# Relative attention: the scratch laid out by partition, the shifted read as one run, the scores written in place

## The chip, the cores and the metric

The program runs on the 8 cores of one Trainium2 chip. Each core executes the same instructions on the same amount of data, without exchanging anything with the others; it computes all eight sequences of the first stages (with its own sequence first) and its own sequence alone in the later ones. The metric is the device time of the slowest core, in microseconds. Of the kernel before, the median of three runs is 2863.41 us, from 2854.82 to 2896.49.

## The reference, cut to what matters

The whole program is four attention layers and four feed-forward layers, each with a residual and a layer norm. The change touches the first one alone, an attention with relative positions over 8 sequences of 512 tokens, 16 heads of 8 channels:

```python
content_score = jnp.einsum('bhsp,bhtp->bhst', q + u, k)
pos_score = jnp.einsum('bhsp,htp->bhst', q + v, pos)
pos_score = _relative_shift(pos_score)
score = (content_score + pos_score) / jnp.sqrt(jnp.float32(P))
weights = jax.nn.softmax(score, axis=-1)
out = jnp.einsum('bhst,bhtp->bhsp', weights, val)

def _relative_shift(x):
    b, h, s, _ = x.shape
    x = jnp.pad(x, ((0, 0), (0, 0), (0, 0), (1, 0)))
    x = x.reshape(b, h, s + 1, s)
    return x[:, :, 1:, :].reshape(b, h, s, s)
```

The shift moves every row of the position scores by one column more than the row above it. So partition p of a tile needs its columns from another offset than partition p + 1.

## The kernel before, in words

One sequence and head is called a head here: 8 x 16 = 128 heads, numbered g, each with 512 rows of scores in four tiles t of 128 rows (P = 128, S = 512, TB = 4).

The shift goes through DRAM. For each tile TensorE makes a window of WIN = 640 columns of position scores (`position`, two matmuls into `p_ps`), ScalarE copies it to `pc` (`keep`), and once the four tiles of a head are there, ScalarE issues one DMA that writes them to a scratch in DRAM (`write`, `rows`). SyncE issues the DMA that reads them back (`read`, `slanted`): in `slanted` the step from one partition to the next is 639 elements where the row is 640 long, so each partition starts one column earlier, and the tile that arrives in `rel` is the shifted one. In the scratch tile t stands first and partition p second, so that the write is 512 runs of 2560 bytes and the read 512 runs of 2048 bytes.

VectorE adds the content scores from `c_ps` to `rel`, writes the sum to `s` and keeps the smallest value of each row in `ntop` (`score`). ScalarE makes the exponentials `ex` from `s` (`exps`), TensorE transposes them (`turn`), VectorE copies the transposed tiles to `et` (`turned`), and after each fourth head TensorE multiplies them by the values (`values`).

The order is written out by hand: each engine runs its own loop over steps i, in which it scores head i + 1, turns head i, makes the window of head i + 5 (AHEAD = 5) and writes head i + 4. The scratch has 5 places, `pc` 3 (KEPT), `rel` 3 (RINGS), `ex` 3 (EXS). Semaphores hold the engines together: a read waits for its write to land (`out_done`) and for the scores of the head that had this place of `rel` three heads ago (`s_ready`); a score waits for the content matmul (`c_ready`), at its first tile for the read (`rel_ready`), and for the exponential that last used its tile of `s` (`ex_ready`). SyncE's queue holds only these 128 reads; the 128 writes stand in ScalarE's queue between its activations. Both queues run on the same 16 DMA engines.

Of the kernel before, what the change touches and what calls it, by code (L numbers as in the profile page):

```python
# [8 lines left out]
ALU = mybir.AluOpType  # L9
ACT = mybir.ActivationFunctionType  # L10
# [5 lines left out]
P = 128  # L16
B, S = 8, 512
# [3 lines left out]
TB = S // P  # L21
# [11 lines left out]
def places(nc, tag):  # L33

    def sb(name, shape, dt=F32):
        return nc.alloc_sbuf_tensor(f"{tag}_{name}", shape, dt)

    def ps(name, shape, dt=F32):
        return nc.alloc_psum_tensor(f"{tag}_{name}_psum", shape, dt)

    def sem(name):
        return nc.alloc_semaphore(f"{tag}_{name}")
    return sb, ps, sem
# [666 lines left out]
AHEAD = 5  # L710
RINGS = 3
KEPT = 3
WIN = S + P
EXS = 3
# [39 lines left out]
def relative_attention(nc, m, tag, a, scratch, shared_consts):  # L754
# [5 lines left out]
    with nc.cleanup_on_exit():  # L760
        sb, ps, sem = places(nc, tag)
# [11 lines left out]
        with nc.cleanup_on_exit():  # L773
# [8 lines left out]
            with nc.Block() as block:  # L782
                @block.sync
                def _(sp):
                    for dst, src in consts:
                        sp.dma_start(dst[:], a[src]).then_inc(loaded, 16)
                    for dst, src in late[:3]:
                        sp.dma_start(dst[:], a[src]).then_inc(rest_loaded, 16)
# [44 lines left out]
        own_k = [sb(f"own_k{u}", [P, S], F16) for u in range(OWNS)]  # L833
        vals = [sb(f"vals{u}", [P, TB, (H + 1) * VC]) for u in range(2)]
        pc = [sb(f"pc{u}", [P, TB, WIN]) for u in range(KEPT)]
        rel = [sb(f"rel{u}", [P, TB, S]) for u in range(RINGS)]
        s = [sb(f"s{t}", [P, S]) for t in range(TB)]
        ex = [[sb(f"ex{u}{t}", [P, S]) for t in range(TB)] for u in range(EXS)]
        et = [[sb(f"et{c}{t}", [P, S]) for t in range(TB)] for c in range(MEMBERS)]
        ntop = sb("ntop", [P, 2, TB])  # L840
# [4 lines left out]
        c_ps, t_ps = ([ps(f"{n}ps{u}", [P, S]) for u in range(2)] for n in ("c", "t"))  # L845
# [6 lines left out]
            rec_ready, on_ready, x_ready = (sem(n) for n in names)  # L852
        out_done = [sem(f"out_done{u}") for u in range(AHEAD)]
        rel_ready = [sem(f"rel_ready{u}") for u in range(RINGS)]
        rows = [scratch[u].rearrange("(t p c) -> p t c", p=P, c=WIN) for u in range(AHEAD)]
        slanted = [bass.AP(scratch[u].tensor, P - 1, [[WIN - 1, P], [P * WIN, TB], [1, S]]) for u in range(AHEAD)]
        sums_of = lambda u: vals[u][:].rearrange("p t (h c) -> p t h c", c=VC)
        at = lambda b: slice(b * S, (b + 1) * S)
        head_of = lambda g: (g // H, (g % H) // MEMBERS, g % MEMBERS)
# [1 line left out]
        with nc.Block() as block:  # L861
# [49 lines left out]
            @block.sync  # L911
            def _(sp):
                def read(g):
                    sp.wait_ge(out_done[g % AHEAD], 16 * (g // AHEAD + 1))
                    if g >= RINGS:
                        sp.wait_ge(s_ready, TB * (g - RINGS + 1))
                    sp.dma_start(rel[g % RINGS][:], slanted[g % AHEAD]).then_inc(rel_ready[g % RINGS], 16)

                sp.wait_ge(zeroed, KEPT + GROUPS + 2)
                for g in range(HEADS):  # L920
                    read(g)
                for u in range(RINGS):
                    sp.wait_ge(rel_ready[u], 16 * ((HEADS - u + RINGS - 1) // RINGS))
# [80 lines left out]
            @block.scalar  # L1004
            def _(act):
                def full_of(operand, scale, bias, end):
                    n = operand_at[operand]
                    if n >= 2:
                        act.wait_ge(split_ready, n - 1)
                    ins = nc.scalar.activation(full[n % 2][:], m_ps[:], ACT.Identity, bias=bias, scale=scale)  # L1010
                    ins.then_inc(full_ready, 1)
                    if end:
                        act.wait_ge(full_ready, n + 1)
                        act.sem_inc(used, 1)

                def shared(job):
                    kind, n = job[0], job_at[job]
                    if kind in ("q", "k", "sum"):
                        act.wait_ge(made, n + 1)
                    if kind == "q":  # L1020
                        full_of(("qu", *job[1:]), -inv_scale, bqu[:, job[2]:job[2] + 1], False)
                        full_of(("qv", *job[1:]), -inv_scale, bqv[:, job[2]:job[2] + 1], True)
                    elif kind == "k":
                        full_of(job, 1.0, bk(job[2]), True)
                    elif kind == "sum":
                        nc.scalar.activation(lnd[:], m_ps[:], ACT.Ln).then_inc(used, 1)
                        act.wait_ge(used, n + 1)
                        if job[1] >= 1:
                            act.wait_ge(on_ready, job[1])
                        nc.scalar.activation(rec[:], lnd[:], ACT.Exp, scale=-1.0).then_inc(rec_ready, 1)  # L1030

                def exps(g, t):
                    act.wait_ge(s_ready, TB * g + t + 1)
                    if t == 0 and g >= EXS:
                        act.wait_ge(t_ready, TB * (g - EXS + 1))
                    nc.scalar.activation(ex[g % EXS][t][:], s[t][:], ACT.Exp, scale=-1.0, bias=ntop[:, g % 2, t:t + 1]).then_inc(ex_ready, 1)  # L1036

                def keep(g, t):
                    act.wait_ge(p_ready, TB * g + t + 1)
                    if t == 0 and g >= KEPT:  # L1040
                        act.wait_ge(out_done[(g - KEPT) % AHEAD], 16 * ((g - KEPT) // AHEAD + 1))
                    first_col = S - P * (t + 1)
                    nc.scalar.activation(pc[g % KEPT][:, t, :], p_ps[:, first_col:first_col + WIN], ACT.Copy).then_inc(pc_ready, 1)  # L1043

                def write(g):
                    act.wait_ge(pc_ready, TB * (g + 1))
                    if g >= AHEAD:
                        act.wait_ge(rel_ready[(g - AHEAD) % RINGS], 16 * ((g - AHEAD) // RINGS + 1))
                    act.dma_start(rows[g % AHEAD], pc[g % KEPT][:]).then_inc(out_done[g % AHEAD], 16)

                act.wait_ge(zeroed, KEPT + GROUPS + 2)
                act.wait_ge(rest_loaded, REST)
                nc.scalar.preload_act_table_set(LN_EXP)
                for i in range(first, last + 1):
                    if i >= MEMBERS + 1 and i % MEMBERS == 1 and i <= HEADS + 1:
                        group = i // MEMBERS - 1
                        act.wait_ge(pv_ready, TB * (group + 1))
                        if group >= 2:
                            act.wait_ge(on_ready, group - 1)
                        nc.scalar.activation(osb[group % 2][:], o_ps[:], ACT.Copy).then_inc(osb_ready, 1)  # L1060
                    for t in range(TB):
                        if 0 <= i + 1 < HEADS:
                            exps(i + 1, t)
                        if t == 0 and 0 <= i + AHEAD - 1 < HEADS:
                            write(i + AHEAD - 1)
                        if i > first and 0 <= i + AHEAD < HEADS:
                            keep(i + AHEAD, t)
                    for job in steps.get(i, ()):
                        shared(job)

            @block.vector
            def _(dve):
                def score(g, t):
                    dve.wait_ge(c_ready, TB * g + t + 1)
                    if t == 0:
                        dve.wait_ge(rel_ready[g % RINGS], 16 * (g // RINGS + 1))
                    if g >= 1:
                        dve.wait_ge(ex_ready, TB * (g - 1) + t + 1)
                    nc.vector.tensor_tensor_reduce(s[t][:], c_ps[t % 2][:], rel[g % RINGS][:, t, :], 1.0, 3.0e38, ALU.add, ALU.min,  # L1079
                                                   ntop[:, g % 2, t:t + 1]).then_inc(s_ready, 1)  # L1080

                def turned(g, k):
# [1118 lines left out]
def model(nc, a):  # L2201
# [13 lines left out]
    def of(prefix):  # L2215
        return {name[len(prefix):]: ap for name, ap in a.items() if name.startswith(prefix)}

    relative_attention(nc, m, "l0a", of("L0_attn_"), scratch, shared_consts)
    m.zt = nc.alloc_sbuf_tensor("model_zt", [P, T], F32)
    m.kept = nc.alloc_sbuf_tensor("model_kept", [P, OWN * S], F32)  # L2220
# [129 lines left out]
```

## Time and profile before

| what | value |
|---|---|
| median of three runs | 2863.41 us (2854.82 to 2896.49) |
| the profiled execution's own time | 2845.15 us |
| its span, on the slowest core (core 1) | 2843.3 us |
| spans of the 8 cores | 2811.6 to 2843.3 us |
| busy share of the span: PE, DVE, ACT, POOL | 77%, 67%, 62%, 45% |
| DMA moved over the span | 377.42 MB, mean 133 GB/s |
| DMA issues of the change: writes and reads of the scratch | 128 and 128, 1280 KB and 1024 KB each |
| their median times from issue to landing | 10.3 us and 9.9 us |

The page cuts the span in 40 slices of 71 us. In the slices 2 to 14, the DMA engines are busy to 90% or more and move about 300 GB/s; that is the attention with the scratch. Behind it they move less than 100 GB/s. The busy shares of the table mix all stages; what counts for this change is read from the first 1060 us.

### The profile page before, as it was taken

To read this page: it belongs to the slowest core of one execution; us is meant where nothing else is said; L and a number is where in the kernel's file an instruction comes from. 1 tells how busy PE (TensorE), PEld (TensorE's weight loads), DVE (VectorE), ACT (ScalarE), POOL (GpSimd) and SP (SyncE) were. 2 spreads that over 40 slices of the span, in tenths; PEclk is the share of its full clock that TensorE was granted. 3 is DMA by queue.
4 is the path that set the end of the run, shared out by engine and by line. 5 is a ranking of instruction groups with operands and counts; after the bars stand their busy time and mean duration, and the time that the engine had idled before them with its cause. 6 is when DMAs were issued, how large, how long until landed. Compare 5 with 4: busy or idle time off the path is not lost. (4 is left out here: it accounts for less than half of the span.)

```text
span 2843.3 us, 49684 instructions; the slowest of 8 cores (2811.6 to 2843.3 us)
## 1 busy us (share of the span) xinstructions
PE 2180.5 (77%) x17330; PEld 1265.0 (44%) x17330; DVE 1909.4 (67%) x3203; ACT 1753.0 (62%) x3536; POOL 1289.8 (45%) x837
## 2 busy tenths in 40 slices
PE   3788888788878877577777777695988889798855
PEld 1444444444444432344444444373655546465532
DVE  2667677666767674299999999324856758576641
ACT  2778777777777755466666676333756656465512
POOL 3454454444445313288888888101432425233220
PEclk7899999999999998799999999796999989898966
DMA  4999999999999970111111100202222222213100
GB/s 137 285 315 299 303 316 307 294 308 305 294 301 320 291 242 3 24 25 14 27 13 28 13 13 2 55 18 84 57 81 67 72 68 67 71 48 88 31 6 19
DMA packets 191108, 377.42 MB, mean 133 GB/s; under 512 B 19718, under 2 KB 38028, under 8 KB 188940
## 3 DMA queue, kind: packets, MB, share of 16 engines
q1 hardware_dynamic: 121836, 203.76, 27.0%
q10 hardware_dynamic: 69024, 170.48, 18.1%
q8 instruction: 140, 2.29, 0.3%
q14 instruction: 108, 0.88, 0.1%
HBM read 161.84 MB, written 168.03 MB: 116 GB/s over the span
## 5 line engine op out<-in xcount | busy, mean ns | idle before, releaser
L673 POOL TENSOR_TENSOR l1a_prob<-l1a_ex,l1a_rec 128x1024 f32<-128x1024 f32 x256 | 514.8, 2011 | 104.8 <-ACT l1a_rec L641 103.8
L1079 DVE CUSTOM_DVE_ANT_0 l0a_s<-l0a_cps_psum,l0a_rel 128x512 f32<-128x512 f32 x512 | 350.6, 685 | 284.1 <-PE l0a_cps_psum L945 150.0
L1043 ACT ACTIVATE l0a_pc<-l0a_pps_psum 128x640 f32<-128x640 f32 x512 | 358.3, 700 | 160.2 <-PE l0a_pps_psum L935 159.2
L1036 ACT ACTIVATE l0a_ex<-l0a_s,l0a_ntop 128x512 f32<-128x512 f32 x512 | 365.8, 715 | 93.2 <-DVE l0a_ntop L1079 90.2
L1086 DVE COPY l0a_et<-l0a_tps_psum 128x512 f32<-128x512 f32 x512 | 352.8, 690 | 46.6 <-PE l0a_tps_psum L953 44.1
L633 ACT ACTIVATE l1a_ex<-l1a_s_psum 128x1024 f32<-128x1024 f32 x256 | 262.7, 1027 | 194.6 <-PE l1a_s_psum L567 194.3
L604 DVE TENSOR_REDUCE l1a_top<-l1a_s_psum 128x128 bf16<-128x1024 f32 x256 | 310.4, 1213 | 26.0 <-PE l1a_s_psum L560 26.0
L953 PE MATMUL l0a_tps_psum<-model_ident,l0a_ex 128*128 128x128 f32 x2048 | 318.6, 280 | 3.5 <-DVE l0a_et L1086 2.8
L880 POOL TENSOR_SCALAR l0a_high<-l0a_x,l0a_marks 128x512 f16<-128x512 f32 x96 | 150.0, 1563 | 372.6 <-ACT l0a_x L1010 372.6
L611 DVE TENSOR_REDUCE l1a_total<-l1a_ex 128x128 f32<-128x1024 f32 x256 | 309.0, 1207 | 2.4 <-ACT l1a_ex L633 2.4
L567 PE MATMUL l1a_s_psum<-l1a_top,l1a_minus 128*128 128x512 bf16 x512 | 156.5, 388 | 160.4 <-DVE l1a_top L604 160.4
L934 PE MATMUL l0a_pps_psum<-l0a_pos,l0a_qv 128*128 128x128 f16 (+3 forms) x512 | 161.1, 315 | 152.1 <-ACT l0a_pc L1043 133.5
L896 POOL TENSOR_SCALAR l0a_own_k<-l0a_kk,l0a_marks 128x512 f16<-128x512 f16 x128 | 199.3, 1563 | 166.3 <-PE l0a_cps_psum L945 166.2
L953 PEld LDWEIGHTS l0a_tps_psum<-model_ident,l0a_ex 128*128 128x128 f32 x2048 | 249.9, 145 | 47.6 <-DVE l0a_et L1086 6.6
L1948 ACT ACTIVATE l2fa_ex<-l2fa_s_psum,l2fa_ntop,l2fa_scq 128x128 f32<-128x128 f32 x384 | 170.6, 456 | 124.0 <-DVE l2fa_ntop L2036 124.0
L1982 POOL TENSOR_TENSOR l2fa_ksum<-l2fa_cos_partk,l2fa_sin_partk 128x512 f32<-128x512 f32 x48 | 66.6, 1387 | 391.7 <-DVE l2fa_sin_partk L2011 311.7
L945 PE MATMUL l0a_cps_psum<-l0a_own_k,l0a_qu 128*128 128x512 f16 x512 | 200.7, 392 | 45.8 <-DVE l0a_ntop L1079 45.6
L934 PEld LDWEIGHTS l0a_pps_psum<-l0a_pos,l0a_qv 128*128 128x128 f16 x512 | 49.9, 98 | 316.0 <-ACT l0a_pc L1043 236.4
L560 PE MATMUL l1a_s_psum<-l1a_own_q,l1a_kk 128*128 128x128 f16 x2048 | 158.3, 221 | 25.7 <-DMA l1a_own_q<-l1a_q_lo 25.4
L560 PEld LDWEIGHTS l1a_s_psum<-l1a_own_q,l1a_kk 128*128 128x128 f16 x2048 | 137.8, 99 | 86.9 <-issue 26.7
L582 PE MATMUL l1a_o_psum<-l1a_prob,l1a_own_v 128*32 128x128 f32 x4096 | 166.7, 281 | 3.0 <-POOL l1a_prob L673 3.0
L935 PE MATMUL l0a_pps_psum<-l0a_pos,l0a_qv 128*128 128x512 f16 (+3 forms) x512 | 159.0, 310 | 0.0
(340 smaller groups left out, 4230.6 us busy)
## 6 DMA issues: line engine op xcount, KB each, us to landing
scratch<-l0a_pc ACTq DMA_DIRECT2D x128, 1280.0 KB, 10.3
l0a_rel<-scratch SPq DMA_DIRECT2D x128, 1024.0 KB, 9.9
l2fa_swappedk<-l2fa_rawk SPq DMA_DIRECT2D x192, 64.0 KB, 2.0
l2fa_swappedq<-l2fa_rawq SPq DMA_DIRECT2D x192, 64.0 KB, 2.0
l2f_wqkv<-in_L_ffn_Wqkv SPq DMA_DIRECT2D x6, 1536.0 KB
l2f_vev<-l2fa_v SPq DMA_DIRECT2D x48, 128.0 KB, 2.3
l1f_w<-in_L_ffn_w SPq DMA_DIRECT2D x16, 256.0 KB, 6.4
l2f_wo<-in_L_ffn_Wo SPq DMA_DIRECT2D x6, 512.0 KB
```

Of the source, the lines that this page charges most:

```text
L560: last = nc.tensor.matmul(s_ps[n % SLOTS][:, b, :], kk[g % 2][:, ts(b * TB + k, P)], own_q[c][:, ts(b * TB + q, P)], start=(b % HALF == 0) ...
L604: nc.vector.tensor_reduce(top[n % SLOTS][:], s_ps[n % SLOTS][:].rearrange("p b q -> p q b"), AX.X, ALU.max).then_inc(top_ready, 1)
L611: nc.vector.tensor_reduce(total[n % EXS][:], ex[n % EXS][:], AX.X, ALU.add).then_inc(total_ready, 1)
L633: nc.scalar.activation(ex[n % EXS][:], s_ps[n % SLOTS][:].rearrange("p b q -> p q b"), ACT.Exp, scale=inv_scale).then_inc(ex_ready, 1)
L673: nc.gpsimd.tensor_tensor(prob[n % PROBS][:].rearrange("p b q -> p q b"), ex[n % EXS][:], rec[n % EXS][:].rearrange("p (q b) -> p q b", b= ...
L934: nc.tensor.matmul(p_ps[:, S - own:S], qv[j][:, t * P:(t + 1) * P], pos[g % H][:, 2 + S - own:2 + S], start=True, stop=True)
L945: nc.tensor.matmul(c_ps[t % 2][:], qu[j][:, ts(t, P)], own_k[g % OWNS][:], start=True, stop=True).then_inc(c_ready, 1)
L953: done = nc.tensor.transpose(t_ps[k % 2][:, ts(t, P)], ex[g % EXS][t][:, ts(k, P)], m.ident[:])
L1036: nc.scalar.activation(ex[g % EXS][t][:], s[t][:], ACT.Exp, scale=-1.0, bias=ntop[:, g % 2, t:t + 1]).then_inc(ex_ready, 1)
L1043: nc.scalar.activation(pc[g % KEPT][:, t, :], p_ps[:, first_col:first_col + WIN], ACT.Copy).then_inc(pc_ready, 1)
L1079: nc.vector.tensor_tensor_reduce(s[t][:], c_ps[t % 2][:], rel[g % RINGS][:, t, :], 1.0, 3.0e38, ALU.add, ALU.min, ntop[:, g % 2, t:t + 1]) ...
L1086: nc.vector.tensor_copy(et[g % MEMBERS][k][:], t_ps[k % 2][:]).then_inc(et_ready, 1)
```

## The change

The scratch of a head is laid out with the partition first and the tile second, so that the four windows of a partition stand one behind the other, 10240 bytes. The write becomes 128 runs of 10240 bytes. The read takes from each partition one run of 2432 elements, 9728 bytes, which covers the four shifted rows and the 128 columns that stand between one and the next; `rel` gets that shape, and tile t of it begins at column 640 t. The step from partition to partition is 2559 elements, one less than the row. The scores are written over the part of `rel` that was read, the tile `s` goes away, and the exponentials read from `rel`. A place of `rel` is therefore free only when the exponentials of its head are done: the read waits for `ex_ready` in place of `s_ready`, and the score's wait for `ex_ready` goes. All five instructions of a tile keep their number, order and shape.

```diff
-        rel = [sb(f"rel{u}", [P, TB, S]) for u in range(RINGS)]
-        s = [sb(f"s{t}", [P, S]) for t in range(TB)]
+        rel = [sb(f"rel{u}", [P, TB * WIN - P]) for u in range(RINGS)]
...
-        rows = [scratch[u].rearrange("(t p c) -> p t c", p=P, c=WIN) for u in range(AHEAD)]
-        slanted = [bass.AP(scratch[u].tensor, P - 1, [[WIN - 1, P], [P * WIN, TB], [1, S]]) for u in range(AHEAD)]
+        rows = [scratch[u].rearrange("(p t c) -> p (t c)", p=P, c=WIN) for u in range(AHEAD)]
+        slanted = [bass.AP(scratch[u].tensor, P - 1, [[TB * WIN - 1, P], [1, TB * WIN - P]]) for u in range(AHEAD)]
...
                     if g >= RINGS:
-                        sp.wait_ge(s_ready, TB * (g - RINGS + 1))
+                        sp.wait_ge(ex_ready, TB * (g - RINGS + 1))
...
-                    nc.scalar.activation(ex[g % EXS][t][:], s[t][:], ACT.Exp, scale=-1.0, bias=ntop[:, g % 2, t:t + 1]).then_inc(ex_ready, 1)
+                    nc.scalar.activation(ex[g % EXS][t][:], rel[g % RINGS][:, t * WIN:t * WIN + S], ACT.Exp, scale=-1.0, bias=ntop[:, g % 2, t:t + 1]).then_inc(ex_ready, 1)
...
-                    act.dma_start(rows[g % AHEAD], pc[g % KEPT][:]).then_inc(out_done[g % AHEAD], 16)
+                    act.dma_start(rows[g % AHEAD], pc[g % KEPT][:].rearrange("p t c -> p (t c)")).then_inc(out_done[g % AHEAD], 16)
...
-                    if g >= 1:
-                        dve.wait_ge(ex_ready, TB * (g - 1) + t + 1)
-                    nc.vector.tensor_tensor_reduce(s[t][:], c_ps[t % 2][:], rel[g % RINGS][:, t, :], 1.0, 3.0e38, ALU.add, ALU.min,
+                    nc.vector.tensor_tensor_reduce(rel[g % RINGS][:, t * WIN:t * WIN + S], c_ps[t % 2][:], rel[g % RINGS][:, t * WIN:t * WIN + S], 1.0, 3.0e38, ALU.add, ALU.min,
```

No instruction changes its place on any engine; what changes in SyncE's queue are the shapes and the waits. Its first five reads before (`l0a_` marks this stage, `out_done0` is the landing of the write to place 0 of the scratch):

```order
L917 DMA l0a_rel<-scratch 128x4x512 [waits l0a_out_done0,l0a_loaded]
L917 DMA l0a_rel<-scratch 128x4x512 [waits l0a_out_done1]
L917 DMA l0a_rel<-scratch 128x4x512 [waits l0a_out_done2]
L917 DMA l0a_rel<-scratch 128x4x512 [waits l0a_s_ready,l0a_out_done3]
L917 DMA l0a_rel<-scratch 128x4x512 [waits l0a_s_ready,l0a_out_done4]
```

From the fourth read on, the place of `rel` had a head before, and its scores must be done. The same five reads now:

```order
L916 DMA l0a_rel<-scratch 128x2432 [waits l0a_out_done0,l0a_loaded]
L916 DMA l0a_rel<-scratch 128x2432 [waits l0a_out_done1]
L916 DMA l0a_rel<-scratch 128x2432 [waits l0a_out_done2]
L916 DMA l0a_rel<-scratch 128x2432 [waits l0a_ex_ready,l0a_out_done3]
L916 DMA l0a_rel<-scratch 128x2432 [waits l0a_ex_ready,l0a_out_done4]
```

The reads stand where they stood, the shape is one row a partition, and the fourth and later ones wait for exponentials.

## Rows read from the trace of the kernel before

**Rows 1.** Page, part 2: share of 16 DMA engines in tenths, GB/s, in 40 slices.

```profile
DMA  4999999999999970111111100202222222213100
GB/s 137 285 315 299 303 316 307 294 308 305 294 301 320 291 242 3 24 25 14 27 13 28 13 13 2 55 18 84 57 81 67 72 68 67 71 48 88 31 6 19
```

**Rows 2.** The exponentials' line, cores 1 and 7: durations, first and last start.

```profile
L1036 ACT ACTIVATE l0a_ex<-l0a_s,l0a_ntop x512: 704/713/726, 69.8 to 1061.8; 128x512 f32<-128x512 f32 x171
...
L1036 ACT ACTIVATE l0a_ex<-l0a_s,l0a_ntop x512: 704/713/725, 70.5 to 1038.3; 128x512 f32<-128x512 f32 x171
```

**Rows 3.** DMA queues from 200 to 1000 us: packets, MB, share of 16 engines.

```profile
DMA packets 108623, 243.35 MB, mean 304 GB/s; under 512 B 3289, under 2 KB 3289, under 8 KB 108556
...
q10 hardware_dynamic: 54261, 134.70, 50.3%
q1 hardware_dynamic: 54295, 107.84, 47.0%
```

**Rows 4.** Who waited for the reads, whole span: core 1, then core 7.

```profile
  DVE l0a_s L1079: 120.0, 48
...
  DVE l0a_s L1079: 89.2, 36
```

**Rows 5.** DMA queues from 508.5 to 514.5 us, both scratch directions at full pace.

```profile
DMA packets 1069, 2.40 MB, mean 400 GB/s; under 512 B 27, under 2 KB 27, under 8 KB 1068
...
q10 hardware_dynamic: 506, 1.27, 54.1%
q1 hardware_dynamic: 562, 1.12, 48.4%
```

**Rows 6.** DMA queues from 505.5 to 508.5 us, reads of the scratch alone.

```profile
DMA packets 240, 0.49 MB, mean 164 GB/s; under 512 B 0, under 2 KB 0, under 8 KB 240
...
q1 hardware_dynamic: 240, 0.49, 87.3%
```

**Rows 7.** DMA queue from 2436.8 to 2439.3 us: a weight load, 12288 bytes a partition.

```profile
DMA packets 83, 1.02 MB, mean 408 GB/s; under 512 B 0, under 2 KB 0, under 8 KB 0
...
q1 hardware_dynamic: 83, 1.02, 95.8%
```

**Rows 8.** DMA queue from 2557 to 2565 us: such a load as a whole.

```profile
q1 hardware_dynamic: 395, 1.70, 62.3%
```

**Rows 9.** DMA queues from 2.8 to 13.2 us: the input, 16384 bytes a partition.

```profile
q10 hardware_dynamic: 440, 2.23, 81.5%
q1 hardware_dynamic: 475, 0.54, 17.4%
```

**Rows 10.** What SyncE's queue waited for, 200 to 1000 us: total us, times, longest.

```profile
SPq L917 <- DMA scratch<-l0a_pc: 601.0, 102, 10.3
SPq L916 <- DVE l0a_ntop L1079: 150.7, 66, 5.2
```

**Rows 11.** Instructions in order of time, 507.6 to 508.5 us: start, us, what.

```profile
507.63 0.68 DVE L1079 CUSTOM_DVE_ANT_0 l0a_s<-l0a_cps_psum,l0a_rel 128x512 f32<-128x512 f32 x1
...
508.43 0.71 ACT L1036 ACTIVATE l0a_ex<-l0a_s,l0a_ntop 128x512 f32<-128x512 f32 x1
```

**Rows 12.** What VectorE waited for, 200 to 1000 us: total us, times, longest.

```profile
DVE l0a_s L1079 <- PE l0a_cps_psum L945: 103.3, 104, 3.0
DVE l0a_s L1079 <- DMA l0a_rel<-scratch: 96.9, 40, 5.5
...
DVE l0a_s L1079 <- ACT l0a_ex L1036: 0.2, 1, 0.2
```

**Rows 13.** Lines of VectorE: the score, and an addition that writes over its input.

```profile
L1079 DVE CUSTOM_DVE_ANT_0 l0a_s<-l0a_cps_psum,l0a_rel x512: 676/681/693, 67.4 to 1061.0; 128x512 f32<-128x512 f32 x171
...
L1102 DVE SCALAR_TENSOR_TENSOR model_xt<-l0a_m_psum,l0a_bo,model_xt x8: 741/742/751, 229.2 to 1079.8; 128x512 f32<-128x512 f32 x8
```

## The prediction, made before the changed kernel ran

> **What bounds the kernel now.** I read the page's slices first. In [rows 1] the DMA engines are at nine tenths or more from the second slice to the fourteenth and fall to nothing behind them: only the attention with the scratch, the first 1060 us, can answer to this change. In [rows 2] the exponentials of core 1, four a head for 128 heads, start from 69.8 to 1061.8 us: 992.0 us for 127.75 heads, 7.765 us a head. Core 7 needs 967.8 us.
>
> The queues of [rows 3] tell what the transfers take of that. From 200 to 1000 us, 800 / 7.765 = 103 heads, the 16 engines have 12800 us to give. The writes (q10) take 50.3% of it, 6438 us, 62.5 a head, or 3.91 us if all 16 engines work on it; the reads (q1) 47.0%, 6016 us, 3.65 us a head. Together 7.56 of 7.765 us: the engines stand still for 3% of the stage. In [rows 4] VectorE's scores waited 120.0 us for the reads, 48 times of 128. So the transfers are as long as the step and end it in some four heads of ten; in the others other work ends it, since in [rows 12] the wait for the content matmul is as large, 103.3 us against 96.9. Both limits lie close together, and that decides how much any change of the transfers is worth.
>
> How much of a wait shows in the span is seen between two cores: core 7 waits 89.2 us where core 1 waits 120.0 [rows 4], and its stage is 992.0 - 967.8 = 24.2 us shorter [rows 2]. 24.2 / 30.8 = 0.79 of a wait shows. If the waits went altogether, core 1 would win 0.79 x 120.0 = 95 us.
>
> **Transfers at full pace.** In the six microseconds of [rows 5] nothing disturbs the engines. The writes took 54.1% of 96 engine-us for 1.27 MB, 40.9 ns a KB (1000 bytes), 104.6 ns for a packet of 2560 bytes; the reads 48.4% for 1.12 MB, 41.5 ns a KB, 85.0 ns for one of 2048. In [rows 7] packets of 12288 bytes took 95.8% of 40 engine-us for 83 of them, 461.7 ns each, 37.6 ns a KB. They went whole, so a run of 10 KB will not be cut either. The line through 2560 and 12288 bytes is 10.7 ns a packet and 36.7 ns a KB. A head before needs at this pace 512 x (104.6 + 85.0) / 16 = 6.07 us of all engines. After, a packet of 9728 bytes costs 367 ns and one of 10240 bytes 386 ns; 128 of each, over 16 engines, make 6.03 us. What three quarters fewer packets save is eaten by the read's larger size, 1.245 MB in place of 1.049. At full pace the edit is worth 0.04 us a head: nothing.
>
> **The stalls.** The stage pays 7.56 us for work of 6.07, so 1.49 us a head are stalls, 0.93 in the reads and 0.56 in the writes. They show in [rows 6]: the reads alone keep the engines 87.3% busy and move 164 GB/s, against 400 in [rows 5]. No row shows a 10 KB packet in this stage, so the price of its stalls is bounded from both sides. If a stall belongs to a packet, a quarter of them is left: 0.37 us, 6.40 us a head, 1.16 less than now. If it belongs to the bytes, the reads' stalls grow by 9728 / 8192 to 1.10 and the writes' stay: 6.03 + 1.10 + 0.56 = 7.69 us, 0.13 more than now. The nearest rows are the two other loads with long packets. In [rows 8], beside little other traffic, 62.3% of 128 engine-us, 79.7 us, went for 395 packets and 1.70 MB, whose price by the line is 395 x 0.0107 + 1700 x 0.0367 = 66.6 us: a factor of 1.20. In [rows 9], when all cores load at the start, the queue with the 16 KB packets took 81.5% of 166.4 engine-us, 135.6 us, for a price of 440 x 0.0107 + 2230 x 0.0367 = 86.5: 1.57, while the short packets of the other queue took 29.0 for 24.9: 1.16. The stage's factor now is 7.56 / 6.07 = 1.25. The end by packets would be 6.40 / 6.03 = 1.06, below both rows of long packets; the end by bytes 7.69 / 6.03 = 1.28, between them. So I take the end by bytes, 0.13 us a head more. With 0.79 of it in the span this is 0.79 x 0.13 x 127.75 = 13 us; the ends are 17 us more and, by packets, the 95 us less at which the waits are used up.
>
> A rule of the skill makes this price smaller. The clean reads of [rows 5], whose runs start at any multiple of 4 bytes, cost as much a KB as the writes within 2%, so the row shows no price for a crooked start. The Trainium skill, "DMA: Bandwidth & Descriptors", section "How a descriptor splits into AXI transactions", says that a run which does not start on a 256-byte boundary fetches from the boundary below it, so that 2048 bytes need 9 transactions and 9728 need 39. By it the reads of a head go from 4608 to 4992 transactions, 8% and not 19%, and an estimate from that page puts the stalls' growth at 0.08 in place of 0.17 us, some 6 us for the 13.
>
> **The other edits.** The read waits for the exponentials in place of the scores. In [rows 11] the score starts at 507.63 and takes 0.68, the exponential behind it starts at 508.43 and takes 0.71: the place of `rel` comes free 0.83 us later. SyncE's queue shows what covers that [rows 10]: after the scores are done it waits on for the write to land, 601.0 us in 102 reads, 5.9 us each. 0.83 us go into that; only if writes landed more than 5 us earlier would the ring gate the read, at most 0.83 us a read, and a read still has two steps ahead of its score. Nothing stands behind a read on SyncE but the next read. The score's wait for `ex_ready` that goes was worth 0.2 us, once [rows 12]. Scores in place: the nearest row is the addition of [rows 13], which writes over its input from PSUM and SBUF as the new score does, 742 ns against the score's 681, but it is another operation. Bounds: 0 and 0.061 x 512 = 31 us, the second only if VectorE ended every tile, and nothing says that it gains. I take 0, since the count of elements read and written stays. ScalarE reads and writes as much as before.
>
> The sum is 13 us on the profiled execution: 2845.15 + 13 = 2858 us. That execution lies 9.7 us below the lowest run shown and 18 below their median of 2863.41, so a timed run would read about 2868.
>
> **Rivals.** (1) *The stalls belong to packets.* For it: the reads at 164 GB/s [rows 6] are slow without the engines being short of pace, as if each short run waited anew for its memory, and the light load of [rows 8] stalls less than the stage. Against it: [rows 9]. The transfers then need 6.40 us, and VectorE's waits go but for a rest; against the bound of 95 us I take 80, since heads that come late for other reasons would still wait a little. 2868 - 80 - 13 = 2775 us, 2.8% under 2855, the lowest run. The Trainium skill, "DMA: Bandwidth & Descriptors", section "Specifications", gives about 358 GB/s to a core when both cores of a memory stream; the 400 GB/s of [rows 5] are above that, the 304 of [rows 3] below. An estimate by it is 2.556 MB / 358 = 7.14 us a head as the least that the bytes allow, which would end the gain at 80 us too.
>
> (2) *The memory gives bytes at its own rate, slower than before.* If the 304 GB/s of [rows 3] are what the memory under eight cores gives, whatever the packets, a head of 2.556 MB takes 8.41 us and one of 2.359 takes 7.76: the transfers end every step, 0.65 x 127.75 = 82 us more, 2858 - 13 + 82 = 2927 profiled and 2937 timed. For it: the engines can move 400 [rows 5] and do not, and both directions stall. Against it: 400 GB/s for 6 us [rows 5] is no fixed rate. It decides if the rate stays under about 310 GB/s over the stage.
>
> (3) *The runs are cut* into shorter packets and nothing changes but the read's size; [rows 7] speak against it. By the short packets' prices it would be 0.19 x 3.65 = 0.68 us a head more, 87 us: as (2).
>
> **How the numbers follow.** The forecast, stalls by bytes and a time near 2868, has 0.53, with its own range from 2825 to 2890 (the in-place bound on one side, half of the gain by packets on the other). Rival (1) has 0.25, rival (2) 0.20, rival (3) 0.02. About 2% is what a measurement of this kernel can tell from no change: under 2806 is faster, over 2921 slower. That gives 0.25 faster, 0.53 the same, 0.22 slower. For 8 in 10 the range reaches from 2780, most of rival (1) that falls short of its full price, to 2930, with the lower half of rival (2).
>
> **What would show it.** Packets of 9728 and 10240 bytes, 256 a head. Over 200 to 1000 us the two queues' shares: 7.69 us a head says bytes, near 6.4 packets; the rate in GB/s tells rival (2) (about 304) from the forecast (about 325). VectorE's wait for the reads: near 130 us in the forecast, near 25 in rival (1), above 180 in rival (2). The score's line at 681 ns and not 742. SyncE's wait for writes still several us a read. I am wrong if the wait for the reads goes to nothing, or if VectorE's new wait is the ring, through reads issued late.

## The result and the profile after

The changed kernel took 2907.68 us in the median of four runs (2890.68 to 2945.51); the kernel before, with a fourth run beside it, 2879.95 us (2854.82 to 2906.12). The ratio is 1.0168, with a 95% interval from 1.0107 to 1.0229: about 48 us slower (0.0168 x 2855). The forecast was 13 us slower. The time lies in the range, and the loss is more than three times the one that was worked out; 1.7% is lost, with 2% still inside the interval. The profiled execution took 2890.68 us, 45.5 more than that of the kernel before. Executions in which the cores of one die ran at a lower clock are left out of every ratio here and below; the kernel with widened reads therefore has a ratio but no undisturbed profile, and the one with four places has its lowest time alone.

The slices of the page, DMA share in tenths and GB/s, answer to [rows 1]:

```profile
DMA  4999999999999991030202010022222322223100
GB/s 153 304 303 296 314 311 307 333 318 324 310 317 317 328 316 48 4 44 5 35 5 34 5 20 2 13 59 76 64 71 59 79 64 69 69 54 86 31 6 19
```

The full stretch is one slice longer, the rate a little higher. Where [rows 2] had the exponentials' line, the slowest core (now core 7) has this one: durations, then first and last start.

```profile
L1035 ACT ACTIVATE l0a_ex<-l0a_rel,l0a_ntop x512: 704/713/727, 69.5 to 1104.3; 128x512 f32<-128x512 f32 x171
```

1034.8 us for 127.75 heads are 8.10 us a head, against 7.765. The 0.335 us more are 42.8 us, nearly all of the 45.5 that the profiled executions differ by: the loss is in this stage. Its DMA queues from 200 to 1000 us, as in [rows 3]:

```profile
DMA packets 28440, 252.57 MB, mean 316 GB/s; under 512 B 3157, under 2 KB 3157, under 8 KB 3157
...
q1 hardware_dynamic: 14197, 122.79, 52.1%
q10 hardware_dynamic: 14180, 129.01, 44.3%
```

800 us are now 98.8 heads. The reads (q1) take 0.521 x 12800 / 98.8 / 16 = 4.22 us of all engines a head, against 3.65; the writes (q10) 3.59, against 3.91. Together 7.81 us of 8.10. The writes, with their long runs, take 8% less; the reads, with 19% more bytes, take 16% more. A head moves 2.556 MB in place of 2.359, 8.3% more, and the rate rose by 3.9%, from 304 to 316 GB/s. 1.083 / 1.039 = 1.042 is the growth of the period, 8.10 / 7.765 = 1.043, as it must be: where the bytes of a head are known, the rate and the period say the same thing twice.

What VectorE waited for in the same stretch, as in [rows 12] (total us, times, longest), and the score's own line, as in [rows 13]:

```profile
DVE l0a_rel L1076 <- DMA l0a_rel<-scratch: 133.2, 46, 6.9
...
DVE l0a_rel L1076 <- PE l0a_cps_psum L944: 101.7, 96, 3.0
```

```profile
L1076 DVE CUSTOM_DVE_ANT_0 l0a_rel<-l0a_cps_psum,l0a_rel x512: 678/681/693, 67.0 to 1103.6; 128x512 f32<-128x512 f32 x171
...
  DMA l0a_rel<-scratch: 162.4, 53
```

The wait for the reads grew from 96.9 to 133.2 us, over the whole span from 120.0 [rows 4] to 162.4; the wait for the content matmul stayed. The score still takes 681 ns. SyncE's queue, as in [rows 10], and the issues of the page with their median us from issue to landing:

```profile
SPq L916 <- DMA scratch<-l0a_pc: 563.7, 99, 9.6
SPq L915 <- ACT l0a_ex L1035: 200.1, 78, 7.4
```

```profile
scratch<-l0a_pc ACTq DMA_DIRECT2D x128, 1280.0 KB, 10.8
l0a_rel<-scratch SPq DMA_DIRECT2D x128, 1216.0 KB, 11.0
```

A read waits first for its place, then for its write, and it is still the write that it waits for longest, 5.7 us each. Writes land 10.8 us after their issue (10.3 before), reads 11.0 (9.9 before).

### The profile page after: what moved, and what is told of

The parts are those of the page before. It is cut to its first block and busy times, and to the rows that moved or that the text cites. A ratio compares the mean times of both kernels' runs of the same rounds, so it can differ in the third digit from the quotient of the medians.

```text
span 2888.8 us, 49303 instructions; the slowest of 8 cores (2863.6 to 2888.8 us)
## 1 busy us (share of the span) xinstructions
PE 2207.4 (76%) x17330; PEld 1275.4 (44%) x17330; DVE 1913.5 (66%) x3203; ACT 1755.4 (61%) x3536; POOL 1289.1 (45%) x837
## 5 line engine op out<-in xcount | busy, mean ns | idle before, releaser
L1076 DVE CUSTOM_DVE_ANT_0 l0a_rel<-l0a_cps_psum,l0a_rel 128x512 f32<-128x512 f32 x512 | 350.6, 685 | 321.1 <-DMA l0a_rel<-scratch 162.4
L673 POOL TENSOR_TENSOR l1a_prob<-l1a_ex,l1a_rec 128x1024 f32<-128x1024 f32 x256 | 514.5, 2010 | 104.8 <-ACT l1a_rec L641 104.8
L1035 ACT ACTIVATE l0a_ex<-l0a_rel,l0a_ntop 128x512 f32<-128x512 f32 x512 | 365.9, 715 | 115.8 <-DVE l0a_ntop L1076 113.5
L952 PE MATMUL l0a_tps_psum<-model_ident,l0a_ex 128*128 128x128 f32 x2048 | 326.8, 285 | 3.5 <-DVE l0a_et L1083 2.8
L952 PEld LDWEIGHTS l0a_tps_psum<-model_ident,l0a_ex 128*128 128x128 f32 x2048 | 256.5, 147 | 49.4 <-DVE l0a_et L1083 6.6
## 6 DMA issues: line engine op xcount, KB each, us to landing
scratch<-l0a_pc ACTq DMA_DIRECT2D x128, 1280.0 KB, 10.8
```

Source lines behind the costliest of these rows:

```text
L673: nc.gpsimd.tensor_tensor(prob[n % PROBS][:].rearrange("p b q -> p q b"), ex[n % EXS][:], rec[n % EXS][:].rearrange("p (q b) -> p q b", b= ...
L952: done = nc.tensor.transpose(t_ps[k % 2][:, ts(t, P)], ex[g % EXS][t][:, ts(k, P)], m.ident[:])
L1035: nc.scalar.activation(ex[g % EXS][t][:], rel[g % RINGS][:, t * WIN:t * WIN + S], ACT.Exp, scale=-1.0, bias=ntop[:, g % 2, t:t + 1]).then_ ...
L1076: nc.vector.tensor_tensor_reduce(rel[g % RINGS][:, t * WIN:t * WIN + S], c_ps[t % 2][:], rel[g % RINGS][:, t * WIN:t * WIN + S], 1.0, 3.0e ...
```

## The experiments

The expectations name these theories. A: the 19% more bytes of the read cost the time. B: the place of `rel` comes free later. C: long runs, or the layout, are slower in themselves. D: the queues take turns by packets, so the one with the longer packets gets the larger share and the other lands late. E: beside long writes the memory gives no more. F: reads arrive late one by one though the engines have room.

Unless said otherwise, a period is the mean over the eight cores, each taken from the first and last start of the exponentials as above (7.65 us a head before, 8.07 after), a work figure is the mean over the cores of what a queue's packets took from 200 to 1000 us, a head and over 16 engines (7.52 and 7.84), and a rate is a head's bytes over the period (308 and 317 GB/s). They come from one profiled execution each, and those move: the first kernel below has a period of 7.54 us where the timed ratio to the kernel before is 1.001. So what a kernel is worth is told by the ratio, timed on the same chip.

**One part each: in place, and long runs.** The first kernel has the scores in place and the later release of `rel`, with layout, runs and bytes of before:

```diff
-        s = [sb(f"s{t}", [P, S]) for t in range(TB)]
-                        sp.wait_ge(s_ready, TB * (g - RINGS + 1))
+                        sp.wait_ge(ex_ready, TB * (g - RINGS + 1))
...
-                    nc.vector.tensor_tensor_reduce(s[t][:], c_ps[t % 2][:], rel[g % RINGS][:, t, :], 1.0, 3.0e38, ALU.add, ALU.min,
+                    nc.vector.tensor_tensor_reduce(rel[g % RINGS][:, t, :], c_ps[t % 2][:], rel[g % RINGS][:, t, :], 1.0, 3.0e38, ALU.add, ALU.min,
```

> The kernel before, with one part of the change alone: the scores are written over the tile that was read, the tile s is gone, and a read waits for the exponentials of three heads ago in place of the scores. Scratch and runs stay as before (512 runs of 2560 bytes out, 512 of 2048 back). Theory A (the loss is the 19% more bytes that the read moves, whose stalls go by the byte): the time of before, ratio 0.996 to 1.004, the reads' and writes' shares of the DMA engines as before (47% and 50%). Theory B (the loss is the place of rel that comes free later, since SyncE waited 200 us for exponentials where it had waited 151 us for scores): most of the loss is here, ratio 1.010 to 1.017, and VectorE's wait for the reads near 160 us in place of 120. Theory C (long packets, or the layout of the scratch, are slower in themselves): as A here.

Measured: ratio 1.001 (0.9988 to 1.0032). The second kernel is the other half: layout, runs and bytes of the change, but a tile `s` of its own (two of them, for room) and the early release:

```diff
+        s = [sb(f"s{t}", [P, S]) for t in range(2)]
-                        sp.wait_ge(ex_ready, TB * (g - RINGS + 1))
+                        sp.wait_ge(s_ready, TB * (g - RINGS + 1))
```

> The changed kernel with the scores in a tile of their own again (two tiles s in turn, since four find no room beside the longer rel, so a score waits for the exponential two tiles ago), and a read waits for the scores as in the kernel before; scratch by partition, runs of 10240 and 9728 bytes as changed. Theory A: as slow as the changed kernel, ratio 1.012 to 1.022. Theory B: at the kernel before or a little under it, 0.985 to 1.003. Theory C: as A. If the two tiles s were a new wait, VectorE's wait for ACT's exponentials would show it with more than 10 us.

Measured: ratio 1.0199 (1.0153 to 1.0244), period 8.05 us, work 4.22 + 3.58, landings 10.6 and 11.2 us; the two tiles `s` made VectorE wait for no exponential. The whole loss is here and nothing of it in the first: B falls, and scores in place cost nothing that can be told.

**Bytes without long runs.** The short runs of before, each lengthened by 96 columns that nobody uses, so that the read has the change's 1.245 MB; in place as in the first kernel:

```diff
+RUN = S + 96
-        slanted = [bass.AP(scratch[u].tensor, P - 1, [[WIN - 1, P], [P * WIN, TB], [1, S]]) for u in range(AHEAD)]
+        slanted = [bass.AP(scratch[u].tensor, P - 1, [[WIN - 1, P], [P * WIN, TB], [1, RUN]]) for u in range(AHEAD)]
```

> The first experiment's kernel (scores in place, scratch by tile as before) with one size changed: each of the 512 runs of the read is 2432 bytes in place of 2048, so the read moves the same 1.245 MB as in the changed kernel, in short packets. The columns read beyond 512 are not used. Theory A: reads 3.65 x 1.1875 = 4.33 us of all engines a head, with writes of 3.91 makes 8.24, 0.4 more than in the changed kernel; the stage is slower than the changed kernel's, ratio 1.022 to 1.035. Theory B: as the changed kernel, 1.012 to 1.020, the same as in the first experiment. Theory C: the extra bytes cost their pace alone, 0.51 us a head, and no long packet stands in the way: 1.005 to 1.015, faster than the changed kernel.

Measured: ratio 1.0273 (1.0237 to 1.0308). Against the first kernel only the bytes differ: 8.3% more a head cost 2.6%, some 75 us (0.0263 x 2843). If all of it lies in this stage, that is 0.585 us a head, 7.6% of 7.65. With short runs the period follows the bytes almost one to one, and that is A. The change with the same bytes, 1.0168 to 1.0199, is 0.7 to 1.0% better: that is what long runs with the layout by partition are worth, and it is less than the bytes cost.

**Long writes, short reads.** The layout by partition and the long write, but the read cut in 512 runs of 2048 bytes; no byte more than before:

```diff
+        rows = [scratch[u].rearrange("(p t c) -> p (t c)", p=P, c=WIN) for u in range(AHEAD)]
+        slanted = [bass.AP(scratch[u].tensor, P - 1, [[TB * WIN - 1, P], [WIN, TB], [1, S]]) for u in range(AHEAD)]
```

> The kernel before with the scratch laid out by partition and written in 128 runs of 10240 bytes, but read in 512 runs of 2048 bytes, four from each partition's row; tile s and its waits as before. Theory A: the read's bytes are those of before, and the long writes are the cheaper ones of the changed kernel (3.60 us of all engines a head in place of 3.91), so the engines need about 7.25 us a head in place of 7.56, and the time falls by 25 to 45 us, ratio 0.984 to 0.992. Theory B: the same as A. Theory C: the long writes or the layout cost something here too, ratio 1.000 to 1.012, with reads dearer than the 3.65 us a head of before.

Measured: ratio 1.0137 (1.0109 to 1.0164): slower, without a byte more, where A had said 0.984 to 0.992. The bytes alone do not tell what a shape of transfer costs. Its DMA queues from 200 to 1000 us, VectorE's wait there (total us, times, longest), and the landings of the page:

```profile
q10 hardware_dynamic: 14148, 128.83, 48.0%
q1 hardware_dynamic: 51807, 102.88, 45.7%
```

```profile
DVE l0a_s L1079 <- DMA l0a_rel<-scratch: 113.3, 20, 8.8
```

```profile
scratch<-l0a_pc ACTq DMA_DIRECT2D x128, 1280.0 KB, 9.0
l0a_rel<-scratch SPq DMA_DIRECT2D x128, 1024.0 KB, 10.3
```

The engines are no longer full, 94% where they were 97%, and the work of a head fell to 7.40 us. Writes land sooner, 9.0 us for 10.3, and reads later, 10.3 for 9.9. VectorE waits half as often as before and more than twice as long each time (20 times 5.7 us; before 40 times 2.4 [rows 12]). This is D in its kind: while packets of both queues were in progress, the writes got 0.58 of the bytes, before 0.53 (worked out from the packets of all cores, 200 to 1000 us, each packet's bytes spread over its own time). Equal turns by packets would have given them 0.83 (10240 of 12288 bytes), so no strict turns are shown.

**The layout by itself.** Partition first, but with rows of 656 columns, so that the writes stay 2560 bytes and the reads 2048:

```diff
+ROW = WIN + 16
+        rows = [scratch[u].rearrange("(p t c) -> p t c", p=P, c=ROW)[:, :, 0:WIN] for u in range(AHEAD)]
+        slanted = [bass.AP(scratch[u].tensor, P - 1, [[TB * ROW - 1, P], [ROW, TB], [1, S]]) for u in range(AHEAD)]
```

> The kernel before with the scratch laid out by partition but with packets as before: each tile's row has 16 unused columns behind it (656 in place of 640), so the write stays 512 runs of 2560 bytes and the read 512 of 2048. Nothing else is changed. Theory C (the layout by partition, its addresses, is what costs in the third experiment, 1.4%): ratio 1.008 to 1.016, with reads dearer than 3.6 us of all engines a head. Theory D (where reads and writes share a DMA engine, they take turns packet by packet, so packets of 10240 bytes beside packets of 2048 give the writes the larger share; the read, which the next score waits for, comes later, and a write that lands early finds no free place of rel): the packets are as before, so the time of before, 0.996 to 1.004.

Measured: ratio 1.0045 (1.0006 to 1.0085), landings 10.2 and 9.7 us. This lies between what D (to 1.004) and C (from 1.008) had said. The layout costs some half a per cent, 0.9% at the end of the interval; C is left with little, and most of the loss of the kernel above comes from its long writes beside short reads.

**The lengths the other way round.** The changed kernel with such rows: short writes, 2560 bytes, and one long read of 9920 bytes a partition (2% more than the change's; the 16 columns between the rows are cleared once):

```diff
+        rows = [scratch[u].rearrange("(p t c) -> p t c", p=P, c=ROW)[:, :, 0:WIN] for u in range(AHEAD)]
+        slanted = [bass.AP(scratch[u].tensor, P - 1, [[TB * ROW - 1, P], [1, (TB - 1) * ROW + S]]) for u in range(AHEAD)]
```

> The changed kernel (scores in place, one run read from each partition) with short writes: each tile's row has 16 unused columns behind it, so the write is 512 runs of 2560 bytes and the read one run of 9920 bytes a partition, 2% longer than in the changed kernel; the unused columns are cleared once at the start. Theory D: now the reads have the larger share, they land earlier than the 11.0 us of the changed kernel (8 to 10) and the writes later than 10.8 (12 to 14). The work of the engines is the highest so far, reads of 4.3 and writes of 3.9 us a head make 8.2, so the time stays above the changed kernel's: ratio 1.015 to 1.030. Theory A alone, without D: the same time, with both landings later by the same amount, near 11.3 us.

Measured: ratio 1.0251 (1.0231 to 1.0272). The landings on the page:

```profile
scratch<-l0a_pc ACTq DMA_DIRECT2D x128, 1280.0 KB, 11.6
l0a_rel<-scratch SPq DMA_DIRECT2D x128, 1240.0 KB, 10.1
```

They turned round: the write is now the later one, by 0.8 us against the change, and the read, with more bytes, the earlier one, by 0.9. D had the direction right and both sizes too large (12 to 14 us and 8 to 10 us). The writes' share of the bytes while both are in progress fell to 0.42. It does not help the time: a read waits for its write to land first, 6.7 us each here (645.9 us in 96 reads from 200 to 1000 us), where it was 5.7 in the changed kernel.

**Four places with long writes.** The kernel with long writes and short reads, scores in place and a fourth place of `rel`, so that a read never waits for its place:

```diff
-RINGS = 3
+RINGS = 4
```

> The third experiment's scratch (by partition, written in runs of 10240 bytes, read in runs of 2048) with the scores in place, so that the room of s becomes a fourth place of rel; a read waits for the exponentials of four heads ago. Theory D: a write that lands early can now be read at once, so the engines do not stand still (6% of the stage in the third experiment) and their lower work of 7.40 us a head counts: ratio 0.984 to 0.997, SyncE's wait for the ring (275 us of 800 in the third experiment) under 60. Theory C: the layout costs as much as without the fourth place, 1.008 to 1.016.

Measured: its lowest time is 2889.26 us where the kernel before has 2835.89, 1.9% more; D had said 0.984 to 0.997, and that did not come. What SyncE's queue waited for from 200 to 1000 us:

```profile
SPq L916 <- DMA scratch<-l0a_pc: 755.9, 98, 12.7
SPq L915 <- ACT l0a_ex L1035: 0.2, 1, 0.2
```

The wait for the place is gone and has moved whole into the wait for the write (with three places and `s` of its own they were 274.9 and 484.5 us, together 759.4); VectorE still waits 109.4 us in 19 times. The places were not what held the reads.

**One step earlier.** AHEAD = 6: the window is made, written and read one step sooner, with six places in the scratch. First for the kernel just told:

```diff
-AHEAD = 5
+AHEAD = 6
```

> The kernel with long writes, short reads and four places of rel, with the windows made and written one step earlier (AHEAD 6 in place of 5, six places of the scratch). Its engines had work for 7.40 us of a head's 7.98 and stood still for the rest, and single reads came up to 8 us late. Theory D (turns packet by packet: the read beside a long write is late, the read alone is early; the spread of the reads is what the steps wait for): one step more covers that spread, so the work of 7.4 us counts and the time goes below the kernel before: ratio 0.980 to 0.993, VectorE's wait for the reads under 50 us. Theory E (the engines' shares hide something else, such as a memory that gives no more beside long writes): the time stays at 1.008 to 1.018, with the wait for the reads near 110 us.

Measured: ratio 0.9999 (0.9974 to 1.0023), 313 GB/s in place of 296, VectorE's wait 61.6 us in 14 times. So late reads were a large part of its loss, which a longer lead covers (F, and the part of D that makes them late), and E falls. But a gain of 0.7 to 2% was expected, since its work was 7.40 us a head; it did not come. With the engines full again the writes' work rose from 3.71 to 3.97 us a head, and the period is that of the first kernel, 7.54. What a packet takes is no property of its length alone: here it grew as the idle time of the engines went. Next the control, the first kernel with four places and the same lead:

```diff
-AHEAD = 5
-RINGS = 3
+AHEAD = 6
+RINGS = 4
```

> The control to it: scratch by tile and short packets both ways as before, scores in place, four places of rel, and the windows written one step earlier. The engines were busy for 98% of the stage without the extra step. Theories A and D: what is short is the engines' time and not the step's warning, so little is won: ratio 0.990 to 1.001. Theory E says nothing else here. If it came below 0.985, the kernel before was limited by the lateness of single reads too.

Measured: ratio 0.9939 (0.9895 to 0.9983), 319 GB/s. VectorE's wait for the reads from 200 to 1000 us is 68.3 us, where the first kernel has 90.4. So the kernel before seems to lose some half a per cent to late reads too, though the lead and the fourth place were not timed apart here; this version beats both kernels at full precision. It also bounds the kernel above: with the same lead and the same places, long writes by partition beside short reads are still 0.6% behind (0.9999 / 0.9939; the two intervals just overlap), so the lead covers about half of what that kernel loses, and not surely all. Last, the changed kernel with AHEAD = 6 and three places:

> The changed kernel with the windows written one step earlier (AHEAD 6, six places of the scratch) and nothing else. Theory A (its engines have 7.84 us of work a head, 19% more bytes to read, and that is the loss): the loss stays for the most part, ratio 1.006 to 1.018, the engines' share at 98% or more. If the loss is the lateness of single reads (F), it goes: 0.985 to 1.002.

Measured: ratio 1.0118 (1.0093 to 1.0142). Its DMA queues, SyncE's waits and VectorE's wait for the reads from 200 to 1000 us:

```profile
DMA packets 29289, 260.26 MB, mean 325 GB/s; under 512 B 3238, under 2 KB 3238, under 8 KB 3238
...
q1 hardware_dynamic: 14612, 126.37, 56.5%
q10 hardware_dynamic: 14613, 133.10, 43.6%
```

```profile
SPq L915 <- ACT l0a_ex L1035: 537.0, 101, 7.5
SPq L916 <- DMA scratch<-l0a_pc: 223.2, 97, 5.0
```

```profile
DVE l0a_rel L1076 <- DMA l0a_rel<-scratch: 162.4, 77, 4.3
```

The lead gives the changed kernel back 0.5%, about as much as the 0.7% that the lead and the fourth place gave the control (1.001 to 0.9939). Single late reads are therefore not likely to be a large part of what the change costs: with the lead on both sides the change is 1.0118 / 0.9939 = 1.018, as without it, while the engines are full and VectorE waits often and briefly (77 times 2.1 us, before the lead 46 times 2.9). One thing is not equal there: the changed kernel has three places, and its reads now wait for them, 537.0 us; what a fourth would do, no run shows.

**Half the bytes.** The kernel before with `pc`, scratch and `rel` in 16 bits (the position scores are rounded to 11 bits):

```diff
-        rel = [sb(f"rel{u}", [P, TB, S]) for u in range(RINGS)]
+        rel = [sb(f"rel{u}", [P, TB, S], F16) for u in range(RINGS)]
```

> The kernel before with the scratch, the window and the tile that is read in 16-bit floats: half of the bytes in as many packets (1280 and 1024 bytes), so the position scores are rounded to 11 bits; nothing else is changed. It tells what the stage takes when the transfers end no step. Theory A: VectorE's wait for the reads (120 us) goes, and by the 0.79 of the prediction 95 us with it, ratio 0.960 to 0.972. If the waits move to other work instead, 0.975 to 0.990. Theories C and D say the same as A.

Measured: ratio 0.9688 (0.9666 to 0.9710), lowest time 2752.34 us. Its DMA queues from 200 to 1000 us, and the exponentials' line:

```profile
q1 hardware_dynamic: 55972, 55.58, 25.9%
q10 hardware_dynamic: 55966, 69.47, 24.4%
```

```profile
L1036 ACT ACTIVATE l0a_ex<-l0a_s,l0a_ntop x512: 707/715/727, 67.6 to 962.2; 128x512 f32<-128x512 f32 x171
```

As many packets a head as before, half the engines' time, 894.6 / 127.75 = 7.00 us a head, and no wait of VectorE for a read in the stretch; the scores, copies and exponentials take as long as before. This is the stage when no transfer ends a step: 0.77 us a head, in the timed runs some 88 us (0.031 x 2843), is all that any change of the transfers can win. Then the change's layout and long runs in 16 bits:

```diff
-        slanted = [bass.AP(scratch[u].tensor, P - 1, [[WIN - 1, P], [P * WIN, TB], [1, S]]) for u in range(AHEAD)]
+        slanted = [bass.AP(scratch[u].tensor, P - 1, [[TB * WIN - 1, P], [1, TB * WIN - P]]) for u in range(AHEAD)]
```

> The kernel with 16-bit scratch, laid out as in the changed kernel: by partition, 128 runs of 5120 bytes out and 128 of 4864 bytes back; scores in a tile of their own. The position scores are rounded to 11 bits as in the other kernel with 16 bits. With half of the bytes no step waited for a transfer, so all theories say that layout and run length make no difference here: the same ratio as that kernel's 0.969, between 0.965 and 0.973. A higher one would mean that the changed layout costs something outside the transfers.

Measured: ratio 0.9708 (0.9681 to 0.9736), period 7.00 us, 183 GB/s. Here the layout, the long runs and the extra bytes cost nothing that can be told: the extra bytes cost only where the transfers set the step.

## Why the prediction was right, and where it was wrong

**The time** fell into the range from 2780 to 2930 us, but not into 2825 to 2890, which the forecast of stalls by bytes had for its own: 2908 lies in the part that was kept for the lower half of rival (2). Direction and cause were as forecast, the size was not, and that the range held owes something to that rival.

**The bound** holds: the transfers end steps in the kernel before, and the 95 us that were worked out as the most to be won stand beside the 88 us that half the bytes won. What the shares of the engines cannot show is that they "stand still for 3%": in the control with the longer lead the shares add up to 102.7%, so packets overlap, and 97% may leave more idle time than 3%.

**Transfers at full pace** hold: 256 packets of the scratch a head, not cut. In the stretch the median packet of the reads took 369 ns and of the writes 385 ns (all cores), where the line had 367 and 386.

**The stalls** went the way that was taken, by bytes, and were too small. This is the first term that was mis-sized. At pace 128 reads of 367 ns over 16 engines are 2.94 us a head; they took 4.22, so 1.28 us of stalls, where 1.10 was forecast and 0.93 stood before. The writes are at 3.59 for 3.09, 0.50 us for the 0.56 forecast. The sum is 7.81 us in place of 7.69, 0.25 us more than before and not 0.13. The reads' stalls grew by 38% on 19% more bytes. What the line at full pace saves on fewer packets did not show, and their whole work went about with the bytes (mean of the cores 3.58 to 4.25 us, a factor of 1.187, where the bytes' is 1.1875; against the 3.47 of the first experiment it is 1.22, so that the digits agree is chance). Nor is such a figure a price that can be carried over: the writes' work of one shape came out at 3.71 or 3.97 us by the lead alone.

The Trainium skill, "DMA: Bandwidth & Descriptors", section "How a descriptor splits into AXI transactions", counts how many transactions an unaligned run needs. That stalls grow with this count, by 8%, an estimate of 6 us in place of the 13, was the prediction's own step. The measurement does not agree with that estimate: 38%, and some 48 us; whether the count itself is as the page has it, no run here shows.

**"0.79 of it shows"** was the second term that was mis-sized. 0.25 us more work a head became 0.335 us more period, a factor of 1.3. The 0.79 came from two cores of one kernel, whose transfers were the same and whose waits differed; it says what a wait is worth, and not what more transfer work makes of a stage whose engines have 3% to spare. It held in the other direction, where all waits went. With 0.13 x 0.79 the forecast was 13 us; 0.335 x 127.75 is 43. Of the factor of 1.3 one part can be seen, the engines a little less full (7.81 of 8.10 us, 96.4%, against 97.3%); what makes it so was not separated. The granted clock of the stretch is 0.94 for 0.97 (1.00 with half the bytes), near the upper of its levels, 2.4 GHz, in all of them, and could have its part.

**The other edits** cost nothing that can be told, as taken: the ring's later release (ratios 1.001 without the long runs; as slow with the early release), the score's wait, and the score in place (681 ns).

**The rivals.** Stalls by packets (1) is out: the reads' work rose. Cut runs (3) is out. Rival (2), bytes at the memory's own rate, came nearer than its chance of 0.20: the rate was to tell, about 304 for it and about 325 for the forecast, and it was 316, above the 310 under which it was to decide; the loss of 48 us lies between 13 and 82 likewise. With short runs (the widened reads) it holds nearly as written: 8.3% more bytes, 7.6% more time in the stage. Between the two profiled executions the rate rose by 3.9% with the long runs, and so about half of the rival's price was paid. VectorE's wait for the reads, 162.4 us, lies between the 130 of the forecast and the 180 of the rival.

What stays open is what sets the rate. All kernels here with four-byte numbers and with engine shares of 96% and more come out between 303 and 325 GB/s in the stretch (slowest core), whatever the length of their packets; whether the memory that the eight cores share or the engines themselves set it, no run told apart.

## What to carry to other kernels

Where a queue of transfers fills a stage, count its bytes first and its descriptors second: runs of 10 KB in place of 2 KB bought some 1% here at equal bytes, and 8% more bytes cost 2.6% of the whole. Take the price of more bytes from the rate of the stage under its own load: with short runs that came out nearly as it stands, with longer runs at once it was too high (82 us for some 48), and a clean stretch plus a share of the stalls was too low (13). Where the transfers end the steps and the engines are 97% full, count extra work in full, not at a discount. Before a shape of transfer is tuned, run the stage once with half the bytes: it tells what the transfers can win at all.

## What the runs showed of the hardware

- Two queues on the same engines do not share them by bytes. While packets of both were in progress, 10240-byte packets beside 2048-byte ones got 0.58 of the bytes and landed first (9.0 us for 10.3), and 2560-byte ones beside 9920 got 0.42 and landed last (11.6 us for 10.1). The kernel with such long writes beside short reads moved no byte more and was 1.4% slower, with engine shares of 94%; the layout without the long writes was 0.5% slower.
- A packet's time depends on the load as well as on its length. The median read of 2048 bytes took 84 ns in the full stage, close to the 85.0 of [rows 5], but the mean 112 and one in twenty above 267; the median of the 9728 bytes is 369, the mean 533, and one in twenty above 1149 (all cores of the kernel before and of the change, 200 to 1000 us). With long writes beside short reads, the writes' work rose from 3.71 to 3.97 us a head when only their lead was changed.
- The engines' shares can add up to more than the time: 55.9% and 46.8% in the control with the longer lead, and 56.5% and 43.6% with 0.4% of other queues in the changed kernel with it. Packets must then overlap in time on an engine, so a share near 100% is not yet a proof that nothing more fits.
